# Joined changes to a two-layer scan, attention and expert kernel: scan order, gate transposes, the last attention's opening, the expert loop

## The chip, the cores and the metric

The kernel runs on all 8 cores of one Trainium2 chip. Two cores share one of the four sequences: both compute everything that needs the whole sequence, and each ends with its own half of the tokens. No data passes between cores while they run. The metric is the device time of the slowest core, in microseconds (us). On a core five engines work side by side, each on its own queue in the order in which it was written: PE (matmuls, results into PSUM banks), DVE (vector operations), ACT (activations and copies), POOL (vector operations on SBUF alone) and SP (which issues DMAs). They wait for each other through semaphores.

## The reference, cut to what matters

```python
x = L0_attn_u                                       # (4, 1024, 128)
h = layernorm(x) * (1 + ca) + sa
x = x + ga * scan(h)                                # 32 heads, state 64 x 64, rotated B and C
h = layernorm(x) * (1 + cb) + sb
gates = sigmoid(h @ w_gate)                         # (heads 8, tokens, experts 8)
gm = one_hot(argmax(gates)) * gates
values = einsum('bhne,ehdk,bnd->bhnk', gm, value_experts, h)
out = softmax_causal(q @ k.T * 8**-1) @ values
x = x + gb * einsum('bhne,ehkd,bhnk->bnd', gm, output_experts, out)
...
x = x + ga2 * attention_16_heads_causal(h)
h = layernorm(x) * (1 + cb2) + sb2
y = ln(h + attention_16_heads_of_8(h))              # queries of the core's own tokens
out = ln(y + sum_e w[:, e] * (relu(y @ W1[e] + b1[e]) @ W2[e] + b2[e]))   # w: the two best of 8
x = x + gb2 * out
```

## The kernel before

Activations lie transposed: 128 channels on the partitions, 1024 tokens along the free dimension. The stages follow one another: layer norm, scan, layer norm, gated attention ("moe" in the code, 4 pairs of heads), its output experts, layer norm, a second attention (8 pairs of heads), layer norm, a last attention of 16 heads of 8 (`ffn_*`), layer norm, the experts (`moe_pe`, `moe_act`, `moe_dve`), layer norm. There is no scheduler between code and engines. Each stage has one function for each engine, and the order of the calls in it is the order of the queue. `Steps` objects count a semaphore up and say what to wait for.

**The scan** takes 16 rounds, each a pair of heads over 8 chunks of 128 tokens. On ACT (`chunks` in `scan_act`) a round copies the transposed B out of PSUM in two halves (`btok`, line 950), copies the rotated C into a block-diagonal tile (`blocks`, line 964, two copies for each half, each of which waits for POOL's sum of that half, line 573), takes the exponentials of the decays (`pairs`, line 955; pairs(0) is called M0, pairs(1) M1) and computes the sines and cosines of the next round (`angles`, lines 917 to 920). On DVE (`scan_dve_chunks`) it carries the states from chunk to chunk (`state`, lines 1150 and 1152), multiplies decays and products (`weigh`, line 1136), and rotates B and C of the next round (`rotate`, lines 1113 and 1115). PE turns B in two halves (T0 and T1, line 734) with the first exponents' products (E0, lines 744 and 750) between them.

**The gates**: DVE computes for 64 pairs of token block and head the sigmoid over 8 experts, the largest (`g_m`), and a one-hot of the first largest (`gate_step`, lines 2009 to 2032). PE turns one-hot (64 rows) and largest (8 rows) to rows over tokens in float32 (`turn_pe`, lines 1988 and 1991), ACT copies both out of PSUM (`turn_act`, line 2000), and this stands in the middle of the written opening order `OPENING[True]` of the gated attention, at `turn0`, ahead of the second head's queries and keys (`qk0`). At the end of that attention the output stage loops over 4 pairs of heads: for each first a step that scales with the largest gate (e below 0, line 1634, `gwide`), then eight steps that mask with one row of the one-hot (line 1636, `wide`) and multiply with the expert's output matrix (line 1647).

**The last attention** multiplies queries and keys in three bfloat16 parts each: ACT brings k and q out of PSUM with their bias (`k_f`, `q_f`, lines 2197 and 2201), DVE casts them (high part), subtracts, casts the rest, subtracts (lines 2255 to 2264), and PE then selects heads with 0/1 matrices into padded rows (`projections`, line 2127, three matmuls each). There are four groups of four heads, g. The loop runs with g from -2: maxima of the scores (PE line 2141, DVE line 2276) run one group ahead of the attention itself, projections two groups. `ffn_jobs(g, u)` names the extra work at step u of 16. For g = -2 there is nothing else to do, so all six projections of group 0 stand one after the other.

**The experts**: for each of 8 experts two hidden matmuls (`hidden`, line 2315, float32, two passes each), the turned weights (`weights`, line 2322), DVE's product, two output matmuls (`outputs`, line 2329). The routing weights come from a chain of small DVE operations (lines 2378 to 2410) at whose end PE turns them (line 2341).

Of the kernel before, what the change touches and what calls it, by code (L numbers as in the profile page):

```python
# [16 lines left out]
ALU = mybir.AluOpType  # L17
# [24 lines left out]
FH, FD = 16, 8  # L42
NEG = -1.0e30
# [64 lines left out]
def adaln_kernel(nc, A, out, parts_dram):  # L108
# [5 lines left out]
    with ctx:  # L114
# [149 lines left out]
        g_m, g_p = cv.take(NT * 8), cv.take(NT * 8)  # L264

        hotT = Carve(arena[0:NE * 8], cv.at + NT * 8 * NE)
        hotT.at = cv.at
        g_e = cv.take(NT * 8, NE)
        hotT = hotT.take(T, dtype=BF16, parts=NE * 8)
# [4 lines left out]
        gT, gwide = (cv.take(*n, parts=P)[NE * 8:NE * 8 + 8] for n in ((T,), (4, P)))  # L274
# [89 lines left out]
        sb_act = steps("sb_act", ["T0", "C00", "C01", "T1", "M0", "silu", "M1", "C10", "C11", "M2", "M3"])  # L364
        sq_act = steps("sq_act", ["sq"])
        sb_dve = steps("sb_dve", ["H0", "H1", "Gm0", "H2", "H3", "H4", "Gm1", "Gm2", "u0", "H5", "H6", "Gm3", "u1"])
# [8 lines left out]
        gt_act = steps("gt_act", ["exp", "hot", "best"])  # L375
        gt_pool = steps("gt_pool", ["ones", "best", "wide0", "wide1", "wide2", "wide3"])
# [4 lines left out]
        fi_act = steps("fi_act", ["k", "racc", "q"])  # L381
        fi_dve = steps("fi_dve", ["h_half", "h_own", "x_half", "x_own"] + [f"{w}{k}" for w in "hrml" for k in range(2)] + ["V"])
# [20 lines left out]
        fh_pe = steps("fh_pe", ["h0", "h1", "wB"])  # L403
# [450 lines left out]
        def scan_act(act):  # L854
# [87 lines left out]
            def chunks(r, p, par, ahead, more=True):  # L942
# [24 lines left out]
                btok(0)  # L967
                blocks(0)
                btok(1)
                pairs(0)  # L970
# [157 lines left out]
        def scan_dve_chunks(dve, r, p, par, ahead):  # L1128
# [42 lines left out]
            if ahead:  # L1171
                rotate_b()
            state(4)
            weigh(1)
# [309 lines left out]
        def att_pe(pe, moe):  # L1484
# [137 lines left out]
            if moe:  # L1622
# [3 lines left out]
                for n in range(NOUT + 1):  # L1626
                    if n < NOUT:
# [3 lines left out]
                        for i, t in enumerate((slice(0, HALF), slice(HALF, T))):  # L1631
                            o = bank(2 + 2 * (n % 2) + i)
                            if e < 0:
                                last = mm(o, gwide[:, r], gT[:, t], start=True, stop=True)
                            else:
                                last = mm(o, wide[:, r, e], hotT[:, t], start=True, stop=True)  # L1636
# [121 lines left out]
        def att_pool(pool, moe):  # L1758

            S = mo if moe else at  # L1760
            if moe:
# [3 lines left out]
                best = slice(NE * 8, NE * 8 + 8)  # L1765
                pool.tensor_tensor(gwide.rearrange("r q (h k) -> r (q h) k", h=2),
                                   ident[best, best].unsqueeze(2).to_broadcast([8, 8, HD]),
                                   one_col[best].unsqueeze(2).to_broadcast([8, 8, HD]), ALU.mult
                                   ).then_inc(*gt_pool.step("best"))
                pool.wait_ge(*gt_pool.upto("best"))  # L1770
                for r in range(2):
                    rest_of_weights(pool, S, r)

# [205 lines left out]
        def turn_pe(pe):  # L1979

            pe.wait_ge(*gt_dve.upto("hot"))
            for at in (6, 7):
                _, name, r = TURNS[True]["turn", at, 0, None]
                if name:
                    pe.wait_ge(*mo.m_dve.upto(name, r))
            for c in range(NT):
                o = bank(6 + c // 4)[:, P * (c % 4):P * (c % 4) + P]
                mm(o[0:NE * 8], g_x[:, 8 * c:8 * c + 8].rearrange("t h e -> t (h e)"), ident, start=True, stop=True)
            for c in range(NT):
                o = bank(6 + c // 4)[:, P * (c % 4):P * (c % 4) + P]  # L1990
                last = mm(o[NE * 8:NE * 8 + 8], g_m[:, 8 * c:8 * c + 8], ident, start=True, stop=True, skip_group_check=True,
                          tile_position=(0, NE * 8))
            last.then_inc(*gt_pe.step("turned"))

        def turn_act(act):

            act.wait_ge(*gt_pe.upto("turned"))
            for step, dst, rows in (("hot", hotT, slice(0, NE * 8)), ("best", gT, slice(NE * 8, NE * 8 + 8))):
                for f in range(2):
                    last = act.activation(v2(dst)[f], bank(6 + f)[rows], ACT.Copy)  # L2000
                last.then_inc(*gt_act.step(step))
# [716 lines left out]
```

## Time and profile before

| | us |
|---|---|
| median of 3 runs | 1319.35 (1313.5 to 1322.06) |
| profiled execution, its own time | 1319.38 |
| its span, slowest core (core 5) | 1317.8 |
| spans of the other cores | 1303.2 to 1317.6 |
| scan rounds, about | 60 to 410 of the span |
| gates and opening of the gated attention, about | 427 to 472 |
| its output stage, about | 655 to 752 |
| last attention, about | 1083 to 1255 |
| experts, about | 1264 to 1307 |

The span runs from the first to the last instruction of a core; the time of the execution is 1.6 us longer. A timeline row gives start, duration, engine, line, operation, destination and sources with shapes, the number of instructions merged in it, and in brackets how long the engine sat idle before and what ended that.

### The profile page before, as it was taken

The numbers are of one execution on the slowest core, as the hardware profiler recorded it, in microseconds if no ns is written. First come the engines' busy times: TensorE is split into PE (matmuls) and PEld (weight loads), VectorE is DVE, ScalarE is ACT, GpSimd is POOL, SyncE is SP. The second block draws the span as 40 slices with busy tenths as digits, with TensorE's granted clock in tenths as the row PEclk, the third lists the DMA queues.
The fourth block names the chain that finished last, engine by engine and source line by source line (L and its number), as shares of the span: only waits on it lengthen the run. The fifth ranks groups of instructions, "written<-read, shape, count | busy, mean of one in ns | idle before, by whom it ended". The sixth has DMA issues, their size and how long they took to land.

```text
span 1317.8 us, 21105 instructions; the slowest of 8 cores (1303.2 to 1317.8 us)
## 1 busy us (share of the span) xinstructions
PE 1150.4 (87%) x5844; PEld 647.2 (49%) x5844; DVE 869.9 (66%) x1320; ACT 674.9 (51%) x940; POOL 619.8 (47%) x646
## 2 busy tenths in 40 slices
PE   5699999999996778989999869999999987898777
PEld 2277777777773545545423246555555432121133
DVE  4768887888873877878644466776777626677122
ACT  4666767676755433453400146666666422466622
POOL 7755565656552657768300007888777640000000
PEclk8889999999999889999989969999999886688969
DMA  5000000000001000100000000000000020000000
GB/s 177 8 2 4 3 4 3 3 3 3 3 3 42 1 0 22 52 2 1 1 16 28 16 6 8 7 3 6 7 7 1 1 78 0 1 1 1 1 1 8
DMA packets 8750, 17.62 MB, mean 13 GB/s; under 512 B 3200, under 2 KB 5120, under 8 KB 8128
## 3 DMA queue, kind: packets, MB, share of 16 engines
q1 hardware_dynamic: 8640, 16.27, 4.1%
q8 instruction: 54, 0.88, 0.3%
q14 instruction: 56, 0.46, 0.1%
HBM read 15.81 MB, written 0.46 MB: 12 GB/s over the span
## 4 chain that ended last, share of the span: by engine, by line
PE 56%; DVE 15%; ACT 12%; issue 11%; POOL 4%; DVEq 0%; DMA 0%; ACTq 0%; POOLq 0%; SPq 0%
PE PS L1592 6%; PE PS L1647 5%; PE PS L1544 4%; PE PS L1564 4%; PE PS L1565 3%; PE PS L2141 3%; PE PS L2163 2%; PE PS L683 2%; DVE arena L1113 2%; PE PS L2127 2%; PE PS L1604 2%; ACT arena L964 2%; PE PS L685 2%; PE PS L684 2%; DVE arena L1899 2%
## 5 line engine op out<-in xcount | busy, mean ns | idle before, releaser
L1737 ACT ACTIVATE arena<-PS 128x1024 f32<-128x1024 f32 (+3 forms) x192 | 124.1, 649 | 195.7 <-PE PS L1565 119.1
L1832 POOL TENSOR_TENSOR arena<-arena 128x896 f32<-128x896 f32 (+6 forms) x154 | 198.3, 1293 | 11.9 <-ACT arena L1737 11.4
L1899 DVE TENSOR_REDUCE arena<-PS 128x1 f32<-128x512 f32 (+3 forms) x288 | 146.8, 550 | 57.3 <-PE PS L1547 40.0
L1592 PE MATMUL PS<-arena 128*64 128x512 f32 (+3 forms) x576 | 114.8, 505 | 3.4 <-POOL arena L1813 2.5
L1564 PE MATMUL PS<-QA,KA 128*128 128x512 f32 (+3 forms) x288 | 112.7, 397 | 3.1 <-DVE QB L1867 2.9
L1813 POOL TENSOR_SCALAR_AFFINE_SELECT arena<-arena 128x128 f32<-128x128 f32 x128 | 47.1, 370 | 132.4 <-ACT arena L1737 132.2
L1544 PE MATMUL PS<-KA,QA 128*128 128x512 f32 (+3 forms) x288 | 97.6, 401 | 10.3 <-ACT QA L1708 5.5
L2276 DVE TENSOR_REDUCE arena<-PS 128x1 f32<-128x512 f32 x128 | 82.5, 685 | 34.2 <-PE PS L2141 33.0
L1565 PE MATMUL PS<-QB,KB 72*128 72x512 f32 (+3 forms) x288 | 102.1, 356 | 0.0
L2090 POOL TENSOR_TENSOR arena<-arena 128x512 f32<-128x512 f32 x4 | 5.1, 1268 | 180.1 <-ACT arena L2212 180.1
L558 POOL TENSOR_TENSOR arena<-arena 128x1024 f32<-128x1024 f32 x16 | 37.8, 2363 | 98.9 <-DVE arena L1115 98.9
L2231 ACT ACTIVATE arena<-PS 128x1024 f32<-128x1024 f32 x64 | 64.4, 1024 | 31.0 <-PE PS L2152 30.5
L1544 PEld LDWEIGHTS PS<-KA,QA 128*128 128x128 f32 x288 | 54.8, 199 | 46.3 <-issue 42.8
L1564 PEld LDWEIGHTS PS<-QA,KA 128*128 128x128 f32 x288 | 57.1, 198 | 41.0 <-issue 37.5
L1957 DVE TENSOR_TENSOR arena<-arena,PS 128x1024 f32<-128x1024 f32 x36 | 43.6, 1220 | 44.9 <-PE PS L1636 36.9
L761 PE MATMUL PS<-arena 128*128 128x256 f32 x256 | 69.8, 396 | 1.4 <-ACT arena L964 1.0
L1647 PE MATMUL PS<-arena 128*128 128x512 f32 x128 | 64.9, 632 | 3.9 <-DVE arena L1957 3.9
L2141 PE MATMUL PS<-arena,scan_w 64*128 64x512 bf16 x128 | 51.8, 472 | 16.9 <-DVE arena L2276 16.8
L1113 DVE SCALAR_TENSOR_TENSOR arena<-arena,small 128x1024 f32<-128x1024 f32 x32 | 53.5, 1672 | 9.3 <-PE PS L750 8.3
L1150 DVE SCALAR_TENSOR_TENSOR arena<-arena,PS 64x64 f32<-64x64 f32 x192 | 53.5, 279 | 8.3 <-PE PS L773 1.4
L1565 PEld LDWEIGHTS PS<-QB,KB 72*128 72x128 f32 x288 | 56.5, 196 | 4.4
L573 POOL TENSOR_TENSOR arena<-arena 128x512 f32<-128x512 f32 x32 | 40.0, 1271 | 37.7 <-DVE arena L1115 37.7
(343 smaller groups left out, 2765.9 us busy)
## 6 DMA issues: line engine op xcount, KB each, us to landing
scan_w<-in_proj SPq DMA_DIRECT2D x3, 1024.0 KB, 13.4
arena<-in_moe_v SPq DMA_DIRECT2D x4, 512.0 KB, 4.4
arena<-in_moe_out SPq DMA_DIRECT2D x4, 512.0 KB, 5.4
scan_w<-in_ffn_experts SPq DMA_DIRECT2D x1, 2048.0 KB, 11.3
scan_w<-in_scan_out SPq DMA_DIRECT2D x1, 1024.0 KB, 18.1
arena<-in_att_qk SPq DMA_DIRECT2D x8, 128.0 KB, 2.1
arena<-in_mod SPq DMA_DIRECT2D x1, 768.0 KB, 8.1
xT<-in_x SPq DMA_DIRECT2D x1, 512.0 KB, 4.6
```

Of the source, the lines that this page charges most:

```text
L761: last = mm(bank(5)[:, 2 * P * k:2 * P * k + 2 * P], Bro[par][:, P * c:P * c + P], Cblk[:, c].rearrange("n h t -> n (h t)"), start=True, s ...
L1113: dve.scalar_tensor_tensor(dst, BCn[k], cols[:, k, bass.ts(p, 1)], cos_t, ALU.add, ALU.mult).then_inc(*sa_dve.step(name + "1"))
L1544: last = mm(B[:, 0:k1 - k0], QA[:, par, h, P * i:P * i + P], KA[:, par, h, k0:k1], start=True, stop=not diag, skip_group_check=True)
L1564: mm(o, KA[:, par, h, P * j:P * j + P], QA[:, par, h, q0:q1], start=True, stop=False, skip_group_check=True)
L1565: last = mm(o, KB[0:KR, par, h, P * j:P * j + P], QB[0:KR, par, h, q0:q1], start=False, stop=not (diag and moe), skip_group_check=True)
L1592: last = mm(bank(i)[64 * h:64 * h + 64, q0 - HALF * i:q1 - HALF * i], V1[:, par, j, h, :], Pq[:, j % 2, h, q0:q1], start=(j == 0), stop=(j ...
L1647: last = mm(bank(i), wo_e[:, r % 2, e, :], v2(masked[:, e % 2, :])[i], start=(n == 2), stop=(n == NOUT), skip_group_check=True)
L1737: act.activation(Pq[:, j % 2, h, P * j:T], bank(2 + 2 * h, 2)[:, P * j:T], ACT.Exp).then_inc(*S.s_act.step(f"e{u}"))
L1832: pool.tensor_tensor(acc[:, h, P * j:T], acc[:, h, P * j:T], Pq[:, j % 2, h, P * j:T], ALU.add).then_inc(*S.s_pool.step(f"a{u}", r))
L1899: dve.tensor_reduce(dst, B[:, 0:n], AX.X, ALU.max).then_inc(*S.m_dve.step(name, r))
L2141: mm(bank(6 + h), Qs[g][a][row, P * i:P * i + P], v2(Ks[g][a])[f][row], start=True, stop=True, tile_position=(64 * h, 0)).then_inc(*fm_pe. ...
L2276: dve.tensor_reduce(mhalf[:, 2 * a + h, f, i:i + 1], bank(6 + h), AX.X, ALU.max).then_inc(*fm_dve.step(f"x{a}{n}{h}"))
```

## The change

Four parts.

1. Scan. On ACT `pairs(0)` and `btok(1)` go ahead of `blocks(0)`. On DVE `weigh(1)` goes ahead of `state(4)`.
2. Gates. The one-hot is written by DVE as bfloat16 into a tile of 88 columns for each token block, `chosen`; the largest gate is split by POOL into three bfloat16 parts (four small operations, waiting for `max`) in the other 24 columns. PE turns 8 blocks of 88 columns in bfloat16 in place of 8 of 64 and 8 of 8 in float32, after also waiting for POOL's last part, ACT copies 88 rows twice in place of 64 and 8 rows twice each, and the step with the largest gate multiplies a 24-row bfloat16 selector (two POOL operations in place of one) with the three parts.
3. Last attention's opening. ACT makes the high and middle parts of k and q, k first, and DVE subtracts; the bias of the residual on ACT and DVE's selection of the core's own x go behind. Of group 0's six projections the first three stay at g = -2, the other three go to steps 0, 1 and 2 of g = -1, behind that step's maxima.
4. Experts. Two experts' hidden matmuls are issued before PE waits for the routing weights, and from then on `hidden(e + 2)` follows `outputs(e)`.

```diff
-                blocks(0)
-                btok(1)
                 pairs(0)
+                btok(1)
+                blocks(0)
...
-            state(4)
             weigh(1)
+            state(4)
...
+                pool.wait_ge(*gt_dve.upto("max"))
+                pool.tensor_tensor(parts_of_best[0], by_chunk[0], one_col.unsqueeze(2).to_broadcast([P, NT, 8]), ALU.mult
+                                   ).then_inc(*gt_pool.step("part0"))
...
+                pool.tensor_tensor(parts_of_best[2], by_chunk[1], parts_of_best[1], ALU.subtract).then_inc(*gt_pool.step("part2"))
...
+            pe.wait_ge(*gt_pool.upto("part2"))
             for c in range(NT):
-                o = bank(6 + c // 4)[:, P * (c % 4):P * (c % 4) + P]
-                mm(o[0:NE * 8], g_x[:, 8 * c:8 * c + 8].rearrange("t h e -> t (h e)"), ident, start=True, stop=True)
...
+                last = mm(bank(6 + c // 4)[0:ROWS, P * (c % 4):P * (c % 4) + P], chosen[:, c], identb, start=True, stop=True)
...
-            for step, dst, rows in (("hot", hotT, slice(0, NE * 8)), ("best", gT, slice(NE * 8, NE * 8 + 8))):
-                for f in range(2):
-                    last = act.activation(v2(dst)[f], bank(6 + f)[rows], ACT.Copy)
+            for f in range(2):
+                last = act.activation(v2(hotT)[f], bank(6 + f)[0:ROWS], ACT.Copy)
...
-                                last = mm(o, gwide[:, r], gT[:, t], start=True, stop=True)
+                                last = mm(o, gwide[:, r], hotT[NE * 8:ROWS, t], start=True, stop=True)
...
+            if g == -1 and u < 3:
+                jobs.append((projections[3 + u], 0))
-            if u in PROJECT and g + 2 < 4:
+            if u in (PROJECT[:3] if g == -2 else PROJECT) and g + 2 < 4:
...
             hidden(0, 0)
+            hidden(1, 1)
             pe.wait_ge(*fg_dve.upto("w"))
...
                 if e + 1 < NE:
-                    hidden(e + 1, (e + 1) % 2)
                     weights(e + 1, (e + 1) % 2)
                 outputs(e, e % 2)
+                if e + 2 < NE:
+                    hidden(e + 2, e % 2)
```

ACT in one scan round before, from the first copy of B to the sine of the next round (`arena` is the SBUF region, `PS` PSUM):

```order
L950 ACTIVATE arena<-PS 128x512
L964 ACTIVATE arena<-arena 64x4x128 x2
L950 ACTIVATE arena<-PS 128x512
L955 ACTIVATE arena<-PS 128x512
L917 ACTIVATE arena<-arena 128x1024
```

and now, with lines numbered four higher:

```order
L954 ACTIVATE arena<-PS 128x512
L959 ACTIVATE arena<-PS 128x512
L954 ACTIVATE arena<-PS 128x512
L968 ACTIVATE arena<-arena 64x4x128 x2
L921 ACTIVATE arena<-arena 128x1024
```

The two copies that wait for POOL moved from the second place to the fourth; both PSUM reads stand ahead of them.

PE at the last attention's opening before, from q's product on (line 2127 a projection of three matmuls, line 2141 a maximum's product):

```order
L2100 MATMUL PS<-h_own,arena 128x512
L2102 MATMUL PS<-arena,hT 128x128 x8
L2127 MATMUL PS<-arena 128x512 x18
L2141 MATMUL PS<-arena,scan_w 128x512 x6
L2127 MATMUL PS<-arena 128x512 x3
```

and now (projections on line 2147, maxima's products on line 2161):

```order
L2120 MATMUL PS<-h_own,arena 128x512
L2122 MATMUL PS<-arena,hT 128x128 x8
L2147 MATMUL PS<-arena 128x512 x9
L2161 MATMUL PS<-arena,scan_w 128x512 x2
L2147 MATMUL PS<-arena 128x512 x3
...
L2147 MATMUL PS<-arena 128x512 x6
```

Nine of the eighteen matmuls went behind the first maxima, three to a step.

## Rows read from the trace of the kernel before

**Rows 1.** The page, part 4: shares of the chain that ended last, by engine.

```profile
PE 56%; DVE 15%; ACT 12%; issue 11%; POOL 4%; DVEq 0%; DMA 0%; ACTq 0%; POOLq 0%; SPq 0%
```

**Rows 2.** Timeline, one scan round, core 5: start, duration, engine, operation, [idle before].

```profile
268.61 1.15 ACT L920 ACTIVATE arena<-arena,half_pi 128x1024 f32<-128x1024 f32 x1
...
269.93 1.29 DVE L1113 SCALAR_TENSOR_TENSOR arena<-arena,small 128x1024 f32<-128x1024 f32 x1 [0.65 <-PE PS L750]
...
271.13 1.28 DVE L1115 SCALAR_TENSOR_TENSOR arena<-arena,small 128x1024 f32<-128x1024 f32 x1
...
271.98 0.60 ACT L955 ACTIVATE arena<-PS 128x512 f32<-128x512 f32 x1
...
279.14 2.22 DVE L1113 SCALAR_TENSOR_TENSOR arena<-arena,small 128x1024 f32<-128x1024 f32 x1
...
282.95 0.39 PE L750 MATMUL PS<-arena 128*128 128x128 bf16 x4
...
283.18 0.61 PE L734 MATMUL PS<-ident,arena 128*128 128x128 f32 x4
...
284.17 1.28 ACT L964 ACTIVATE arena<-arena 64x512 f32<-64x512 f32 x2 [1.96 <-POOL arena L573]
...
286.58 1.28 ACT L917 ACT_TABLE_LOAD   x1
```

**Rows 3.** Timeline, the gates' turn in the opening of the gated attention.

```profile
440.86 3.31 PE L1988 MATMUL PS<-ident,arena 128*64 128x128 f32 x16 [2.94 <-DVE arena L2028]
...
443.92 0.32 POOL L1795 TENSOR_TENSOR arena<-arena 128x64 f32<-128x64 f32 x1
...
444.50 0.68 DVE L1886 SCALAR_TENSOR_TENSOR QB<-PS,QA 64x512 fp32r<-64x512 f32 x1
...
446.11 2.17 ACT L2000 ACTIVATE arena<-PS 64x512 bf16<-64x512 f32 x4 [5.37 <-PE PS L1991]
...
447.36 0.39 PE L685 MATMUL PS<-h_hi,wqk_lo 128*128 128x512 f32 x1
...
448.30 0.59 ACT L1699 ACTIVATE KA<-PS 64x512 fp32r<-64x512 f32 x1
```

**Rows 4.** Timeline, output stage: a masking step and a step with the largest gate.

```profile
667.96 0.60 PE L1636 MATMUL PS<-arena 64*128 64x512 bf16 x2
...
680.20 1.98 PE L1634 MATMUL PS<-arena 8*128 8x512 f32 x4
```

**Rows 5.** Timeline, the last attention's opening and first maxima.

```profile
1087.47 1.11 ACT L2197 ACTIVATE arena<-PS,small 128x1024 f32<-128x1024 f32 x1 [3.99 <-PE PS L2097]
...
1090.85 1.82 DVE L2258 TENSOR_TENSOR arena<-arena 128x512 f32<-128x512 f32 x2
...
1095.48 6.20 PE L2127 MATMUL PS<-arena 128*128 128x512 bf16 x18 [4.34 <-DVE arena L2264]
...
1102.15 4.01 DVE L2276 TENSOR_REDUCE arena<-PS 128x1 f32<-128x512 f32 x6 [5.68 <-PE PS L2141]
...
1107.08 1.29 DVE L2276 TENSOR_REDUCE arena<-PS 128x1 f32<-128x512 f32 x2 [0.91 <-PE PS L2141]
...
1111.13 1.29 DVE L2276 TENSOR_REDUCE arena<-PS 128x1 f32<-128x512 f32 x2 [1.24 <-PE PS L2141]
```

**Rows 6.** Busy times by stretch, core 5: stretch, length, PE, PEld, DVE, ACT, POOL, granted clock.

```profile
1095.00:1101.60 6.60, 6.12 (x18) 2.18 (x18) 1.48 (x2) 3.26 (x5) 0.00 (x0) 0.65 0.00 0
...
1107.00:1130.00 23.00, 17.48 (x42) 3.60 (x42) 16.03 (x27) 3.48 (x6) 0.00 (x0) 0.50 0.00 1
```

**Rows 7.** Timeline, the experts' start.

```profile
1266.11 3.74 PE L2315 MATMUL PS<-arena,scan_w 128*128 128x512 f32 x4
...
1272.49 0.60 PE L2341 MATMUL PS<-ident,arena 128*8 128x128 f32 x4 [2.63 <-DVE arena L2410]
...
1275.88 3.78 PE L2315 MATMUL PS<-arena,scan_w 128*128 128x512 f32 x4
...
1280.14 1.88 PE L2329 MATMUL PS<-arena,scan_w 128*128 128x512 f32 x4
```

More of the change, by code:

```diff
@@ L42 @@
 FH, FD = 16, 8
+ROWS = NE * 8 + 3 * 8
 NEG = -1.0e30
@@ L273, in adaln_kernel @@
         cv.at = at_wide
-        gT, gwide = (cv.take(*n, parts=P)[NE * 8:NE * 8 + 8] for n in ((T,), (4, P)))
+        gwide = cv.take(4, P, dtype=BF16)[NE * 8:ROWS]
+        cv.at = at_wide + 2 * T
+        chosen = cv.take(NT, ROWS, dtype=BF16)
         cv.at = place + 4 * T + 2 * T + T + 8 * T
@@ L1172, in scan_dve_chunks @@
                 rotate_b()
+            weigh(1)
             state(4)
-            weigh(1)
             if ahead:
@@ L1764, in att_pool @@
                 pool.wait_ge(*gt_pool.upto("ones"))
[L1765 to L1769, printed above, removed]
+                best = slice(NE * 8, ROWS)
+                dst = gwide.rearrange("r q (h k) -> r (q h) k", h=2)
+                part = [ident[best, NE * 8 + 8 * n:NE * 8 + 8 * n + 8].unsqueeze(2).to_broadcast([24, 8, HD]) for n in range(3)]
+                pool.tensor_tensor(dst, part[0], part[1], ALU.add).then_inc(*gt_pool.step("best0"))
+                pool.wait_ge(*gt_pool.upto("best0"))
+                pool.tensor_tensor(dst, dst, part[2], ALU.add).then_inc(*gt_pool.step("best"))
                 pool.wait_ge(*gt_pool.upto("best"))
@@ L2197, in ffn_act @@
             act.activation(k_f, bank(2, 2), ACT.Identity, bias=col(vec_cols, 6)).then_inc(*fi_act.step("k"))
+            act.wait_ge(*fi_act.upto("k"))
+            act.activation(split[1][0], k_f, ACT.Copy).then_inc(*fi_act.step("h1"))
+            act.wait_ge(*fi_pe.upto("q"))
+            act.activation(q_f, bank(0), ACT.Identity, scale=FD ** -0.5, bias=col(vec_cols, 5)).then_inc(*fi_act.step("q"))
+            act.wait_ge(*fi_act.upto("q"))
+            act.activation(split[0][0], q_f, ACT.Copy).then_inc(*fi_act.step("h0"))
+            for k, src in ((1, k_f), (0, q_f)):
+                act.wait_ge(*fi_dve.upto(f"r{k}"))
+                act.activation(split[k][1], src, ACT.Copy).then_inc(*fi_act.step(f"m{k}"))
             act.wait_ge(*fi_dve.upto("h_own"))
             act.activation(racc, h_own, ACT.Identity, bias=col(vec_cols, 0)).then_inc(*fi_act.step("racc"))
-            act.wait_ge(*fi_pe.upto("q"))
-            act.activation(q_f, bank(0), ACT.Identity, scale=FD ** -0.5, bias=col(vec_cols, 5)).then_inc(*fi_act.step("q"))
             def bank1(g, u):
```

79 lines of the change are left out of this document (41 added, 38 removed).

## The prediction

> **What bounds the kernel now.** I read the chain of waits first: PE carries 56% of it, DVE 15%, ACT 12%, and 11% is issue [rows 1]. No engine bounds the whole; each of the four edits has to be priced in its own stage, from the wait that ends last there. So I went on to the timeline of each stage, and for one of them to the busy times by stretch, because the clock differs there.
>
> Scan: look for the ring that closes once a round. The cosine on ACT ends at 269.76 and DVE, idle for 0.65, starts to rotate B at 269.93 [rows 2]; from there DVE works almost without a gap to the rotation of C, whose sum on POOL releases ACT's two block copies at 284.17; behind these stand two PSUM copies, and only then, at 286.58, the table load in front of the next sines [rows 2]. So a round lasts as long as this ring, and what stands on ACT between 284.17 and 286.58 stands on it.
>
> Gates: PE turns for 5.2 us (440.86 until ACT starts at 446.11), ACT then copies until 448.28, and the first copy of the next keys starts at 448.30, though its product was done at 447.75 [rows 3]. Output stage: a step with the largest gate holds PE for 1.98 us, a masking step for 0.60 [rows 4], and PE has no gap there. Last attention: PE waits 4.34 us for DVE's last part, then issues 18 matmuls, and DVE's first reduction comes at 1102.15 [rows 5]. Experts: PE waits for the routing weights until 1272.49, and after them spends 1275.88 to 1280.14 on the second expert's hidden matmuls and weights before the first output [rows 7].
>
> **The change part by part.** The sum is made against the profiled execution, 1319.38 us (span 1317.8 and 1.6 around it), which is the median of the runs (1319.35) to 0.03.
>
> *Scan, 16 rounds.* E0 is done at 282.95 + 0.39 = 283.34 and T1 at 283.18 + 0.61 = 283.79, while ACT is idle for 1.96 us before 284.17 [rows 2]. So both PSUM copies, 0.60 each [rows 2], find room in that idle time: M0 from 283.5 (0.15 for the semaphore) to 284.1, T1's copy to 284.6, the block copies 284.5 to 285.8. The table load follows at 285.8 instead of 286.58: 0.8 us sooner. The block copies end 0.3 later than before (285.45), and PE's product of B and C reads them; but that product stands behind the states' product, which waits for T1's copy and now starts earlier, so I charge nothing. If that cover failed it would cost the 0.3. On DVE, weigh(1) now stands first behind the rotation of B, which ends at 272.41; its M1 is ready at 272.58 and a semaphore [rows 2], about 272.65. Before, a state step filled that time; now DVE stalls, with the state step and everything else of the round queued behind it: 0.2 us lost. Net 0.8 - 0.2 = 0.6 a round, and the ring closes over DVE and POOL with the rest shifted alike. 15 rounds prepare a successor: 8.9 us (15 x 0.59). Bounds: 0, if another wait is only just covered, and 12.0 (15 x 0.8), if the stall on M1 does not show. R6 and L6's loads on SP follow PE and move with it.
>
> *Gates, opening.* Eight bfloat16 matmuls take the place of 32 float32 passes; four of 128 columns take 0.39 [rows 2], so about 1 us replaces 5.2. PE reaches the maxima when DVE has the queries' remainder, at 445.18 instead of 445.9, and ACT's copies (two in place of four) are over long before 447. The keys' copy then starts 0.15 behind its product, which comes 0.7 sooner: 447.2 instead of 448.30, a gain of 1.1. Against it stand POOL's four operations of 128x64, 0.32 each [rows 3]. They need the largest gate and so lie beside DVE's next two steps, which read two SBUF tiles. They also hold back PE's turn if they are late: 4 x 0.32 and four semaphores are under 2 us, against four DVE steps until the one-hot, so they are not. What POOL does to DVE is shown in the scan: the same rotation takes 1.29 with POOL idle and 2.22 beside a POOL operation [rows 2]. In full measure that would be 4 x 0.32 = 1.3 lost; I take half, 0.6, since the two steps fill only part of the time. Net -0.5; bounds +0.2 and -1.1. POOL's second selector operation lies in its wait for ACT, long before.
> The Trainium skill says of this place (GPSIMD Engine Reference, 1. Specifications) that POOL's SBUF interfaces are shared with the vector engine and that they contend when a vector instruction has two SBUF inputs, as these two have. The 2.22 against 1.29 agrees; by this rule in full the term would be +0.2 instead of -0.5.
>
> *Output stage.* Four steps with the largest gate go from 1.98 to 0.60: 1.38 each [rows 4]. The first lies in a wait for the last normalization and gives nothing, the other three lie in PE's unbroken row: -4.1. Bounds: -4.4 (with a hand-over saved in each), and -2.4, if PE, idle for longer before the first masked products, returns at the lower clock for four more passes (4 x 0.43, the pitch of these passes at the full clock, 1.98 less the last one's drain, is also what the lower clock adds to each).
>
> *Last attention's opening.* ACT: k_f ends at 1087.47 + 1.11 = 1088.58 [rows 5], the high part of k by 1089.7, q_f by 1090.3, its high part by 1090.9 (0.60 for 512 columns). DVE's subtractions take 1.82 for 512 and 1024 columns [rows 5], so 1.2 and 0.6: k's done at 1091.0, q's at 1091.7; ACT's middle parts follow at 1092.1 and 1092.7, DVE's low parts at 1093.4 and 1094.0. PE starts at 1094.1 instead of 1095.48: 1.4 sooner.
> The Trainium skill advises against this (ScalarE: Activation LUTs, Rules for kernel authors): simple elementwise work belongs on the vector engine. By it the move would lose; copy by copy it does, but in the chain ACT's four copies run beside DVE's subtractions, and the sum of the steps above is shorter.
> Then nine matmuls instead of eighteen. At the lower clock a matmul is issued every 0.43; 18 took 6.20, part of them at the full clock [rows 5]. Nine end at 1098.0, q's copy at 1098.7, DVE's first reduction at 1099.3 instead of 1102.15. But the other nine come back between the maxima. Where a projection stands there, DVE waits 1.24 [rows 5], a pair without one 0.24: 1.0 for each at a granted clock of 0.50 [rows 6], that is at the lower level of 1.2 GHz. At the full level, where six reductions ran in 4.01 and the next waited 0.91 for its projection [rows 5], I take 0.4. Three projections, one of them beside another: step 3's first reduction, at 1107.08 before, comes at about 1105.1 at the full clock and 1108.2 at the lower (pairs 1.53 apart instead of 1.34). I take -1.0; bounds +1.1 and -2.0. The selection of the own x, two passes over 512 columns, lies in DVE's idle time from 1095 to 1099; the residual's bias on ACT likewise.
>
> *Experts.* From the first output on the order on PE is what it was, so this part is only the second expert's hidden matmuls leaving the stretch 1275.88 to 1280.14. 4 passes of 0.86 go ahead of the turn: the first four, from 1266.11, end at 1269.55, these at 1272.98, 0.5 past 1272.49 [rows 7]. The routing weights' turn is 0.5 later, and the first output comes at 1275.9 + 0.5 + 0.7 (the weights: before, the last hidden pass ended at 1279.66, with about 0.2 of drain, and the output came at 1280.14) = 1277.1 instead of 1280.14: -3.0. If the clock rises during the longer run, nothing is late and the first output waits only for DVE's product: 1275.8, -4.3. If PE then meets the outputs at the lower clock, -1.4 remains (four passes, 0.43 more each). I take -3.3.
>
> Sum: 8.9 + 0.5 + 4.1 + 1.0 + 3.3 = 17.8. 1319.4 - 17.8 = **1301.6 us**.
>
> **The rivals.** First, the scan does not follow: the 0.8 on ACT turns into waits of DVE or POOL. For it: POOL's overlap stretches the rotation of C to 2.22 [rows 2], so POOL's queue is nearly as long as DVE's. Against it: that queue starts with the rotation of B and moves with it. The rest alone is 8.9: 1310.5.
> Second, slower: the block copies, 0.3 later in every round, hold up PE's product and with it the first weighing, and DVE's stall on M1 adds its 0.2: 0.5 x 16 = +8.0. With the opening at the lower clock, +1.1, POOL's price in full, +0.2, and the low ends of the output stage (-2.4) and the experts (-1.4), that is +5.5: 1324.9. It decides from 0.16 us a round on, where these other terms (2.5) are used up. Against it: ACT is what DVE waits for before the rotation [rows 2].
> Third, the projections' half only changes place: the lower clock holds from 1099 on, and that part costs 1.1 instead of giving 1.0: 1303.7. It stays within the forecast's own range.
>
> **How the numbers follow.** Forecast 0.68, own range 1296 to 1306; the scan that does not follow 0.26, 1307 to 1314; slower 0.04; 0.02 for better than 1296. All high ends together would give 1319.4 - 23.8 = 1295.6; the low end is taken into the first rival, 1312. So the range is 1295 to 1312. A measurement of this kernel tells 1% (13 us) from no change; its runs lay 0.65% apart. Faster by over 1% means under 1306.2: 0.70. Within 1%: 0.26. Slower: 0.04.
>
> **What would show it.** In the changed profile: the table loads before the sines 0.6 us closer together from round to round than now, and DVE idle 0.2 before weigh(1); in the output stage 0.60 where 1.98 stood; PE's first projection about 6.6 us behind the start of k_f's copy (8.0 before), and step 3's first reduction 2 us sooner or 1 us later than before, by the granted clock there; the routing weights' turn directly behind eight hidden passes, and the first output 3 us sooner against it. The forecast is wrong if the round is as long as now, or if DVE's gates get longer by more than the turn gets shorter.

## The result, and the profile after

The changed kernel takes 1302.99 us in the median of 8 runs, the kernel before 1320.64 us in the median of its 8 runs: 17.65 us less. Two of the runs after and one of those before were slower ones, with some cores at a lower granted clock, and the ratio leaves them out: without them the medians are 1301.41 and 1319.35 us, 17.9 us apart. The ratio is 0.9865, its 95% interval 0.9829 to 0.9901, so the kernel is faster by a little over 1%. Measured once more beside a last version (below), the changed kernel has a ratio of 0.9877 (0.9838 to 0.9917).

The forecast was 1301.6 us and a gain of 17.8. The totals agree better than the steps behind them do. This table holds, for the two profiled executions, the time from one named instruction to another, as a mean over the cores without a long stretch at a granted clock of 0.81 (six of eight in each; before, cores 4 and 5 had one in the last attention, after, cores 0 and 1 one in the scan):

| stretch, from start to start unless said | before | after | difference | forecast |
|---|---|---|---|---|
| first table load of the scan | 47.5 | 49.3 | +1.8 | |
| first to last table load of the scan's sines | 324.1 | 313.3 | -10.8 | -8.9 |
| to the gates' sigmoid | 59.6 | 59.7 | +0.1 | |
| sigmoid to the keys of the next pair of heads | 43.8 | 43.4 | -0.4 | -0.5 |
| to the output stage's sums, then to its first products | 188.8 | 189.8 | +0.9 | |
| its products, to the end of the last | 88.4 | 84.1 | -4.4 | -4.1 |
| second attention, to k_f's copy | 332.6 | 332.2 | -0.4 | |
| k_f's copy to the end of the last reduction | 130.3 | 127.2 | -3.1 | -1.0 |
| to the routing weights' turn | 47.1 | 47.1 | 0 | |
| turn to the experts' first output | 7.9 | 3.4 | -4.5 | -3.3 |
| to the end | 37.8 | 37.7 | -0.1 | |
| span | 1307.9 | 1287.1 | -20.9 | -17.8 |

The second attention's row hides a spread that no part of the change touches: 327.8 to 341.1 us on these cores before and 326.7 to 339.1 after, so its difference of 0.4 is no finding. Four of five terms came out larger than forecast, three of them plainly. The measured gain is 3 us less than that of these cores: it is taken from the slowest core, and in both profiled executions this is one of the two left out here.

The chain's shares, which answer to [rows 1], are those of core 1, the slowest now:

```profile
PE 71%; DVE 12%; issue 7%; ACT 6%; POOL 3%; DMA 0%; DVEq 0%; ACTq 0%; POOLq 0%; SPq 0%
```

ACT's share fell from 12% to 6%. It was ACT's part of the scan that had carried it: between the first and the last table load in front of the sines, on core 5, the chain lay on ACT for 89 us of 323 before and lies there for 24 of 313 now (on core 2, 48 and 20). One scan round on core 5, answering to [rows 2] (lines now numbered four higher):

```profile
279.14 0.39 PE L754 MATMUL PS<-arena 128*128 128x128 bf16 x4
...
279.36 0.61 PE L738 MATMUL PS<-ident,arena 128*128 128x128 f32 x4
279.67 0.60 ACT L959 ACTIVATE arena<-PS 128x512 f32<-128x512 f32 x1 [1.31 <-PE PS L754]
...
280.17 0.59 ACT L954 ACTIVATE arena<-PS 128x512 f32<-128x512 f32 x1
...
280.64 1.27 ACT L968 ACTIVATE arena<-arena 64x512 f32<-64x512 f32 x2
...
281.94 1.28 ACT L921 ACT_TABLE_LOAD   x1
...
285.33 1.15 ACT L924 ACTIVATE arena<-arena,half_pi 128x1024 f32<-128x1024 f32 x1
...
286.65 1.28 DVE L1117 SCALAR_TENSOR_TENSOR arena<-arena,small 128x1024 f32<-128x1024 f32 x1 [0.88 <-ACT arena L924]
...
289.40 0.69 DVE L1140 TENSOR_TENSOR arena<-PS,arena 128x512 f32<-128x512 f32 x1 [0.27 <-ACT arena L959]
```

M0 (line 959) and T1's copy (line 954) stand where ACT was idle for 1.96 before; the table load follows the two block copies at once and comes 2.80 behind the start of E0's products, where it came 3.63 behind (282.95 to 286.58). DVE's stall in front of weigh(1) is the 0.27 in the last row.

The gates' turn on core 5, answering to [rows 3]:

```profile
430.22 0.81 POOL L1781 TENSOR_TENSOR arena<-arena,one_col 128x64 bf16<-128x64 f32 x1 [1.47 <-DVE arena L2038]
...
430.97 0.69 DVE L2042 TENSOR_TENSOR arena<-arena,prio 128x512 f32<-128x512 f32 x1
431.16 0.66 POOL L1784 TENSOR_TENSOR arena<-arena 128x64 f32<-128x64 f32 x1
...
431.97 0.29 POOL L1786 TENSOR_TENSOR arena<-arena,one_col 128x64 bf16<-128x64 f32 x1
...
433.51 0.61 PE L2005 MATMUL PS<-identb,arena 128*88 128x128 bf16 x8 [2.31 <-DVE arena L2046]
...
437.99 0.45 PE L1548 MATMUL PS<-KA,QA 128*128 128x128 f32 x1 [3.86 <-DVE QB L1903]
...
441.27 0.59 ACT L1703 ACTIVATE KA<-PS 64x512 fp32r<-64x512 f32 x1 [5.97 <-PE PS L689]
```

The turn takes 0.61 instead of 5.2, and then PE waits 3.86 for DVE. From its first maximum's product at 437.99 to the keys' copy it now takes 3.28; before, it was 2.36 (445.94 to 448.30). PE's busy time and granted clock in the stretch in between (the columns of [rows 6]):

```profile
438.00:441.00 3.00, 3.00 (x11) 2.52 (x12) 1.95 (x5) 0.00 (x0) 2.71 (x5) 0.50 0.00 0
```

A granted clock of 0.50 is the lower level: PE comes back from its wait at 1.2 GHz. The output stage on core 5, answering to [rows 4]:

```profile
657.07 1.01 PE L1640 MATMUL PS<-arena 64*128 64x512 bf16 x2 [3.52 <-DVE arena L1974]
...
677.22 0.60 PE L1638 MATMUL PS<-arena 24*128 24x512 bf16 x2
677.75 1.98 PE L1651 MATMUL PS<-arena 128*128 128x512 f32 x4
```

The step with the largest gate takes 0.60, as a masking step does. The last attention's opening on core 5, answering to [rows 5]:

```profile
1078.25 1.11 ACT L2217 ACTIVATE arena<-PS,small 128x1024 f32<-128x1024 f32 x1 [3.14 <-PE PS L2117]
1079.45 1.06 ACT L2219 ACTIVATE arena<-arena 128x1024 bf16<-128x1024 f32 x1
...
1080.61 1.99 DVE L2283 TENSOR_TENSOR arena<-arena 128x1024 f32<-128x1024 f32 x2 [3.92 <-ACT arena L2219]
...
1083.09 1.83 DVE L2286 TENSOR_TENSOR arena<-arena 128x1024 bf16<-128x1024 f32 x2 [0.48 <-ACT arena L2226]
...
1085.06 2.75 PE L2147 MATMUL PS<-arena 128*128 128x512 bf16 x9 [3.52 <-DVE arena L2286]
...
1089.45 1.29 DVE L2299 TENSOR_REDUCE arena<-PS 128x1 f32<-128x512 f32 x2 [2.16 <-PE PS L2161]
...
1095.32 2.61 DVE L2299 TENSOR_REDUCE arena<-PS 128x1 f32<-128x512 f32 x4 [0.53 <-PE PS L2161]
```

From k_f's copy (0) PE's first projection comes at 6.81 (8.01 before), the first reduction at 11.20 (14.68), step 3's first at 17.07 (19.61). And the experts' start, answering to [rows 7]:

```profile
1246.58 5.48 PE L2338 MATMUL PS<-arena,scan_w 128*128 128x512 f32 x8
...
1253.13 0.60 PE L2365 MATMUL PS<-ident,arena 128*8 128x128 f32 x4 [1.08 <-DVE arena L2435]
...
1256.51 1.95 PE L2352 MATMUL PS<-arena,scan_w 128*128 128x512 f32 x4 [0.29 <-DVE arena L2448]
```

Eight hidden passes take 5.48 and end 1.08 ahead of the turn; the first output comes 3.38 behind the turn, where it came 7.65 behind.

### The profile page after: what moved, and what is told of

The parts are those of the page before. It is cut to its first block, busy times and chain, and to the rows that moved or that the text cites. A ratio compares the mean times of both kernels' runs of the same rounds, so it can differ in the third digit from the quotient of the medians.

```text
span 1302.4 us, 21051 instructions; the slowest of 8 cores (1277.6 to 1302.4 us)
## 1 busy us (share of the span) xinstructions
PE 1143.9 (88%) x5812; PEld 657.9 (51%) x5812; DVE 860.8 (66%) x1316; ACT 675.0 (52%) x942; POOL 623.0 (48%) x651
## 4 chain that ended last, share of the span: by engine, by line
PE 71%; DVE 12%; issue 7%; ACT 6%; POOL 3%; DMA 0%; DVEq 0%; ACTq 0%; POOLq 0%; SPq 0%
PE PS L1596 6%; PE PS L1651 5%; PE PS L1548 5%; PE PS L765 4%; PE PS L1568 4%; PE PS L1569 3%; PE PS L687 3%; PE PS L689 3%; PE PS L688 3%; PE PS L2161 2%; PE PS L824 2%; PE PS L802 2%; PE PS L2183 2%; PE PS L1608 2%; DVE arena L1101 2%
## 5 line engine op out<-in xcount | busy, mean ns | idle before, releaser
L562 POOL TENSOR_TENSOR arena<-arena 128x1024 f32<-128x1024 f32 x16 | 37.8, 2365 | 96.0 <-DVE arena L1119 96.0
L2258 ACT ACTIVATE arena<-PS 128x1024 f32<-128x1024 f32 x64 | 64.4, 1024 | 26.6 <-PE PS L2172 26.5
L765 PE MATMUL PS<-arena 128*128 128x256 f32 x256 | 74.1, 416 | 2.8 <-DVE arena L1154 0.9
L959 ACT ACTIVATE arena<-PS 128x512 f32<-128x512 f32 x64 | 38.0, 594 | 64.7 <-PE PS L754 31.9
L1974 DVE TENSOR_TENSOR arena<-arena,PS 128x1024 f32<-128x1024 f32 x36 | 43.6, 1220 | 40.8 <-PE PS L1640 37.0
L2161 PE MATMUL PS<-arena,scan_w 64*128 64x512 bf16 x128 | 47.0, 430 | 17.1 <-DVE arena L2299 15.9
L1900 DVE TENSOR_TENSOR KA<-PS,KA 64x512 fp32r<-64x512 f32 x48 | 33.3, 694 | 38.6 <-ACT KA L1703 37.6
```

Of the source, the lines that this page charges most:

```text
L765: last = mm(bank(5)[:, 2 * P * k:2 * P * k + 2 * P], Bro[par][:, P * c:P * c + P], Cblk[:, c].rearrange("n h t -> n (h t)"), start=True, s ...
L2161: mm(bank(6 + h), Qs[g][a][row, P * i:P * i + P], v2(Ks[g][a])[f][row], start=True, stop=True, tile_position=(64 * h, 0)).then_inc(*fm_pe. ...
L2258: act.activation(P4[:, k % 2, 2 * a:2 * a + 2].rearrange("p a t -> p (a t)"), bank(2 + 2 * a, 2), ACT.Exp).then_inc(*fa_act.step(f"e{u}"))
```

## The experiments

Distances named here are read on all eight cores, from the start of one instruction to that of another; where a single number stands, it is their median.

**1 and 2. The scan's two halves apart.** ACT's new order alone, on the kernel before (the first lines of the change's diff):

> The kernel before with ACT's new order in the scan alone (DVE still state(4), then weigh(1)). Read: the distance between two table loads in front of the sines in the steady rounds; 21.38 us before, 20.66 with both parts. Theory of the prediction (ACT's copies give 0.8, the DVE swap costs 0.2 by its stall): 20.5 to 20.6 without the swap, thus shorter than with both parts. Rival (the swap is what lets the gain through, since weigh(1) releases PE and POOL): 20.9 to 21.3, longer than with both.

DVE's swap of `state(4)` and `weigh(1)` alone, on the kernel before:

> The kernel before with the DVE swap alone (weigh(1) ahead of state(4); ACT's order as before). Theory of the prediction: DVE stalls 0.2 on the second exponential in front of weigh(1) and gets nothing for it: round 21.5 to 21.6 against 21.38. Rival (PE and POOL get their product earlier and the stall is made good): 21.2 or less; or no change, 21.38.

Two table loads in front of the sines, one round apart, on core 5: of the first kernel,

```profile
299.62 1.28 ACT L917 ACT_TABLE_LOAD   x1
...
320.16 1.28 ACT L917 ACT_TABLE_LOAD   x1
```

and of the second:

```profile
299.91 1.28 ACT L917 ACT_TABLE_LOAD   x1
...
321.38 1.28 ACT L917 ACT_TABLE_LOAD   x1
```

The rounds last 20.54 and 21.47, with the cores' medians within 0.04, against 21.38 before and 20.66 with both. ACT's order gives 0.84 a round, and DVE's swap costs 0.09 alone and 0.12 beside it. Both halves have the sign that the prediction gave them (0.8 won, 0.2 lost), and the rival (the swap lets the gain through) is out: the scan is better without the swap.

**3. The turn five times over.** The changed kernel, with PE kept busy in its wait by the same eight matmuls:

```diff
-            for c in range(NT):
+            for c in list(range(NT)) * 5:
                 last = mm(bank(6 + c // 4)[0:ROWS, P * (c % 4):P * (c % 4) + P], chosen[:, c], identb, start=True, stop=True)
```

> The changed kernel, with the gates' eight bfloat16 turns issued five times over into the same place, so that PE is busy for some 3 us where it now waits 3.9 us for DVE. Read on all cores: from the first maximum's product to the second head's keys' copy on ACT (2.36 before, 3.29 changed) and from the sigmoid's first step to that copy (16.8 before, 17.06 changed on the cores with the 1.62 us step). Theory (the shorter turn leaves PE idle and the next products run at 1.2 GHz, which gives back the 0.7 that the turn had won): the granted clock at the maxima is higher, 3.29 falls to 2.4 or less, 17.06 to 16.2 or less, though PE does more work. Rival (the copy waits for DVE, ACT or POOL): 3.3 and 17.0 or more stay.

On core 2, the longer turn, the first maximum's product, the keys' copy:

```profile
433.26 3.67 PE L2005 MATMUL PS<-identb,arena 128*88 128x128 bf16 x40 [2.32 <-DVE arena L2046]
...
437.74 0.30 PE L1548 MATMUL PS<-KA,QA 128*128 128x128 f32 x1 [0.81 <-DVE QB L1903]
...
439.61 0.59 ACT L1703 ACTIVATE KA<-PS 64x512 fp32r<-64x512 f32 x1 [1.51 <-PE PS L689]
```

and PE's granted clock behind the first maximum:

```profile
437.80:440.80 3.00, 3.00 (x16) 2.29 (x16) 2.24 (x6) 1.47 (x3) 2.71 (x5) 1.00 0.02 5
```

With more work on PE the copy comes earlier, and by how much goes with the granted clock in the 3 us behind the maximum: 1.87 behind it on three cores (clock 1.00), 2.6 on two (0.75), 2.95 on two (0.56) and 3.29 on core 4 (0.50), where it was 3.29 on all eight. Core 4 had the same extra work and waited only 0.88, and won nothing:

```profile
436.30:439.30 3.00, 2.96 (x10) 2.54 (x11) 2.00 (x5) 0.34 (x1) 2.71 (x5) 0.50 0.02 5
```

So the lower clock behind PE's wait, and not the wait by itself, is what gave the shorter turn's gain back, and extra work does not keep the clock up on every core. The sigmoid's first step takes 0.96 to 1.62 from core to core, whatever the kernel. Counted from its end, the copy comes at 14.75 in the median instead of 15.44, and at 14.03 on the three cores at 1.00; the next pair's keys come at 40.8 instead of 42.1. On the two cores with the long step the copy came at 16.7 from the sigmoid's start, not at the 16.2 of the theory: their clock was 0.56.

**4. The casts alone.** The changed kernel with all six projections back at g = -2:

```diff
-            if g == -1 and u < 3:
-                jobs.append((projections[3 + u], 0))
-            if u in (PROJECT[:3] if g == -2 else PROJECT) and g + 2 < 4:
+            if u in PROJECT and g + 2 < 4:
```

> The changed kernel with all six projections of group 0 back at g = -2: of the last attention's opening only ACT's casts remain. Read from the start of k_f's copy, medians of the cores: first projection 8.0 before, 6.8 changed; first reduction 14.2 and 11.2; seventh reduction (step 3) 18.4 and 16.9; thirteenth (step 6) 24.1 and 21.3; last reduction's end 130.4 and 127.4. Theory of the prediction (the casts give 1.4, the move of the projections 2.9 at the front and takes back up to all of it): first projection 6.8, first reduction 13.0, thirteenth 22.8, the end 129.0 to 129.2. Rival (it is the move that gives the 3 us, because PE then keeps its full clock for longer; the casts' 1.2 are lost to a lower clock): the end at 130 or more.

On core 4, the projections and the first reductions, k_f's copy having begun at 1076.35:

```profile
1083.17 4.04 PE L2145 MATMUL PS<-arena 128*128 128x512 bf16 x18 [3.44 <-DVE arena L2284]
...
1087.64 3.92 DVE L2297 TENSOR_REDUCE arena<-PS 128x1 f32<-128x512 f32 x6 [2.23 <-PE PS L2159]
```

The first reduction comes at 11.29 on seven cores (12.98 on one), the thirteenth at 21.3, the last ends at 127.5. The first projection (6.8) is as the theory had it; everything behind it is not. The 18 matmuls, 6.20 in [rows 5], take 4.04 here: PE begins them at the full clock, 1.00 in the 3.5 us from 6.5 on. On the core with 12.98 it was 0.68, and the end came at 129.3. So the casts alone bring the end as far forward (130.4 to 127.5) as both edits do (127.4), and the rival, that the move gives it, falls too.

**5. The move alone,** on the kernel before, with the same two lines of `ffn_jobs` as the change:

> The kernel before with only the projections moved (three of group 0's six behind the first maxima; DVE still casts). From the start of k_f's copy, medians of the cores: first projection 8.0, first reduction 14.2, thirteenth reduction 24.1, end of the last 130.4 in the kernel before; 6.8, 11.2, 21.3 and 127.4 in the changed one; 6.8, 11.3, 21.2 and 127.5 with the casts alone. Theory after that run (the casts alone give the 3 us, the move only shifts the same matmuls): first reduction 2 to 3 earlier than before, 11.2 to 12.2, but the thirteenth 23.5 to 24.1 and the end 129.7 to 130.4. Rival (the move is worth as much, and the two only don't add up): the thirteenth 21.5 to 22.5, the end 127.5 to 128.5.

Four cores had a stretch at 0.81 in this attention; on the other four the first reduction came at 13.1 to 13.2, the thirteenth at 22.6 to 23.8, the end at 127.8 to 129.5. The first reduction is later than the theory said, and the end is nearer to the rival: the move alone gives 1 to 2.6 us, and the two edits don't add up.

**6 and 7. Useful work in the gates' wait.** The changed kernel, with one token moved in the opening order:

```diff
-                "g00 g10 g20 g30 g40 g50 g60 g70 V01 qk1 dup1 twice1 V11 turn0 x100 x110 x141 x150 qk0 "
+                "g00 g10 g20 g30 g40 g50 g60 g70 V01 qk1 dup1 twice1 V11 turn0 qk0 x100 x110 x141 x150 "
```

> The changed kernel with one token moved in the written opening order: the second head's queries and keys (qk0) stand straight behind the gates' turn, ahead of the first head's four maxima, where PE now waits 3.9 us for DVE. Read on all cores from the sigmoid's start: the second head's keys' copy 16.9 (median) changed, the next pair's 43.6. Theory (PE's idle time is free and the clock is kept up by useful work): the keys' copy at 11 to 13, the next pair's keys 1.5 to 3 earlier, 40.6 to 42.1. Rival (DVE is the bound there: it takes four more steps ahead of the first maxima, so these are 2.8 later): the next pair's 43 to 45.

and with `twice0` moved ahead as well:

> As e6_keys_early, with the doubling of the second head's queries (twice0, on ACT) moved ahead of the four maxima as well. Theory: the same as e6 on DVE and PE, and ACT's doubling 1 earlier; the next pair's keys at 40.5 to 42 from the sigmoid's start. Rival: no difference from e6, since ACT has nothing else to do there.

On core 4 of the first, where PE now goes on from the turn at once:

```profile
431.81 0.61 PE L2005 MATMUL PS<-identb,arena 128*88 128x128 bf16 x8 [2.26 <-DVE arena L2046]
432.23 0.48 PE L687 MATMUL PS<-h_hi,wqk_hi 128*128 128x512 f32 x1
...
433.62 0.59 ACT L1703 ACTIVATE KA<-PS 64x512 fp32r<-64x512 f32 x1
```

The keys' copy stands 11.1 behind the sigmoid (16.9), the next pair's keys 40.3 in the one and 40.4 in the other (43.7): 3.4 us, above the range that the theory gave, and nothing more from `twice0`. The delay that the rival named did come: DVE's first maximum stands 15.3 behind the end of the sigmoid's first step instead of 12.8. But the four steps that now stand ahead of it are then done, and DVE no longer waits for the second head's keys between its maxima, so the rival's price is out. The theory's other half, that this work keeps the clock up, was not borne out: in the 3 us behind the first maximum's product the granted clock was 0.50 to 0.61 on seven of eight cores. The gain is the moved work, not the clock.

**8 and 11. PE kept busy ahead of the projections.** In both kernels, the sixteen V matmuls issued twice over:

```diff
-            for c in range(NT):
+            for c in list(range(NT)) * 2:
                 last = mm(bank(4, 2)[:, P * c:P * c + P], hT[:, P * c:P * c + P], wv_f, start=True, stop=True)
```

On the changed kernel:

> The changed kernel, with the sixteen V matmuls of the last attention's opening issued twice over into the same place: 2 us more work for PE in the 3.8 us in which it waits for the casts. From the start of k_f's copy: first reduction 10.35 on two cores and 11.2 to 11.7 on six in the changed kernel; end of the last reduction 126.2 on the two and 127.0 to 127.7 on the six. Theory (the difference between the two groups is the clock with which PE comes back from its wait): 10.35 on most cores, the granted clock 1.00 there, the end near 126.2. Rival (the clock falls at its own time whatever PE does, or V's later end holds up DVE): 11.2 or more on most cores as now.

First reduction 10.35 on six cores and 10.8 on two, which had a granted clock of 0.81 there; the end 124.3 to 126.8 on the six. In the last version below, with the same edit, it is 10.34 or 10.35 on all eight. Without the edit, five profiles with the same opening have it at 10.35 on 19 of 40 cores (two of eight in the first), and none of the 19 is among the four that had 0.81 there. On the kernel before:

> The kernel before, with the sixteen V matmuls of the last attention's opening issued twice over and nothing else: DVE still casts and all six projections stand at g = -2, but PE waits some 2.5 us for them instead of 4.3 to 4.8. From the start of k_f's copy, before: first projection 8.05, first reduction 14.21, thirteenth 24.09, end 130.4. Theory (of the casts' 2.9 us only 1.2 come from the shorter chain, 1.7 from the clock with which PE starts the projections): first projection as before, 8.0 to 8.1, first reduction 12.5 (8.05 + the 4.47 that it takes with the casts alone), thirteenth 22.4, end about 128.7. Rival (the casts themselves give all): 14.2 and 130.4 stay.

This missed. Seven cores stay at 13.8 to 14.2, and one, core 6, comes at 12.45 and ends at 128.66, as the theory had it. Busy times by stretch (the columns of [rows 6]) from 6.5 to 10 behind k_f's copy: on core 0,

```profile
1092.40:1095.90 3.50, 1.71 (x5) 0.79 (x7) 2.56 (x3) 0.69 (x1) 0.00 (x0) 0.79 0.00 0
```

and on core 6:

```profile
1088.25:1091.75 3.50, 1.80 (x9) 0.98 (x11) 2.48 (x3) 1.11 (x2) 0.00 (x0) 1.00 0.00 0
```

The 1.7 us between the two groups of cores go with the granted clock. But doubled V matmuls keep it up only in the changed kernel, where PE then waits 1.74 for the projections (core 3 of the last version), and not before, where it still waits 3.01 on core 0. Nor is the wait alone the cause: core 6 waited 3.87 and came back at 1.00. There the clock had stood at 1.00 from k_f's copy on, and on core 0 it had been at 0.63 in the stretch around that copy.

**9 and 10. What the runs point to, together.** The changed kernel without DVE's swap, with `qk0` behind `turn0`, and with V twice over; beside it the changed kernel again, on the same chip:

> What the runs so far point to, together: the changed kernel without the DVE swap in the scan (state(4) again ahead of weigh(1)), with the second head's queries and keys straight behind the gates' turn, and with the V matmuls of the last attention issued twice over. From the runs before: the steady round 20.54 instead of 20.66 (15 x 0.12 = 1.8), the next pair's keys 40.3 instead of 43.7 behind the sigmoid's start (3.4), the end of the last reduction 126.2 instead of 127.4 behind k_f's copy (1.2): 6.4 us less than the changed kernel, about 1296.6 where that has 1303, and a ratio to the kernel before of about 0.982. If the gains are taken back later (a stage behind that starts at another point of the clock), 0.985 to 0.987 as the changed kernel.

> The changed kernel once more, on the same chip as e9_joined, so that the two are measured against the same runs of the kernel before. 0.983 to 0.990 is expected by every theory; it shows how well the two can be told apart.

The ratio is 0.9804 (0.9773 to 0.9834), 1289.18 us in the median of six runs, against 0.9877 (0.9838 to 0.9917), 1296.88 us, for the changed kernel: the intervals don't meet. By the ratios the gain is about 9.6 us, by the medians 7.7, where 6.4 were expected. The round is 20.54, the next pair's keys stand at 40.4, the last reduction ends at 125.6.

**12. The experts' part alone,** on the kernel before (the last part of the diff above):

> The kernel before with the experts' part alone. From the routing weights' end on DVE to their turn on PE 0.15 before and changed; from that turn to the first output 7.81 before, 3.38 changed. By the prediction's sum (the second expert's passes at the lower clock make the turn 0.5 late): 0.65 and 4.1. By its other bound (the clock rises during the longer run of hidden passes and nothing is late): 0.15 and 3.4 on every core, as in the changed kernel, and so 4.3 to 4.4 less. Rival (part of that gain comes from the earlier parts' other phase): between 3.4 and 7.8, unequal over the cores.

On core 4, the eight hidden passes, the turn and the first output:

```profile
1255.03 5.51 PE L2316 MATMUL PS<-arena,scan_w 128*128 128x512 f32 x8
...
1261.39 0.60 PE L2343 MATMUL PS<-ident,arena 128*8 128x128 f32 x4 [0.85 <-DVE arena L2413]
...
1264.77 1.95 PE L2330 MATMUL PS<-arena,scan_w 128*128 128x512 f32 x4 [0.29 <-DVE arena L2426]
```

The turn stands 0.15 behind the weights and the first output 3.38 behind the turn, on all eight cores. The part is worth 4.4 to 4.5 by itself, and its other bound is the one that holds.

## Why the prediction was right, and where it was not

The time and its sign came out as forecast, but of its five terms only the output stage's was right in step and size.

*Scan, 8.9 forecast, 10.8 found.* The mechanism is the predicted one: the ring closed over ACT, the copies fit into its idle time, and DVE stalls on M1. [Rows 2] puts DVE's wait of 0.65 down to PE's line 750, which ended at 269.81, 0.05 behind the cosine; the code lets DVE wait there for the cosine, as the prediction read it, and the changed kernel's row names ACT. ACT's 0.8 is 0.84 and the stall's 0.2 a loss of 0.12, so a steady round gains 0.72 and not 0.59. The first rival, that the scan does not follow, needed a round as long as before. What the prediction had wrong is where the ring closes afterwards: not over DVE and POOL, but by the profile's chain on core 5 over PE, with 214 us of the scan's 313 (66 of 323 before), DVE 41 and POOL 3.

*Gates' opening, -0.5 forecast, -0.4 found in the table and a loss over more profiles.* Right was that PE reaches the maxima 0.7 sooner: in the median 12.15 behind the end of the sigmoid's first step, instead of 12.90. The step that failed is that the keys' copy follows 0.15 behind a product that comes 0.7 sooner: the product was priced at the clock that it had before. On all 32 cores of four profiles with this opening the copy comes 3.29 behind the first maximum's product; on 48 cores of six profiles with the old one 1.89 or 2.36. Run 3 shows the clock to be the cause. At the full clock the predicted step does hold: there the copy comes 1.87 behind the product. Wrong too was POOL's price of 0.6. DVE's steps beside POOL took 0.69, as the steps without it did; POOL's own first two took 0.81 and 0.66, where a POOL operation of that shape took 0.32 [rows 3] and its third, beside a step of DVE with one input, 0.29. By the rule of the Trainium skill (GPSIMD Engine Reference, 1. Specifications) the two contend when DVE reads two SBUF tiles, and they did, but here POOL paid for it; in the scan it is DVE, with 2.22 in place of 1.29 [rows 2]. Over all these profiles the stretch from the sigmoid to the next pair's keys is 1.0 longer with the change (43.78 against 42.76 in the mean, of which a longer first step makes 0.05), outside the bounds given for this term.

*Output stage, -4.1 forecast, -4.4 found in its products.* Three steps of 1.98 became 0.60, each 1.38 less, from one pair of heads to the next 21.24 instead of 22.62. Some of it is lost ahead of them, in the way that the lower bound named: from the start of the stage's sums (products with a matrix of ones) to its first products it takes 8.26 at a granted clock of 0.76 to 0.96 and 9.5 to 9.96 at 0.53 to 0.71. The first was so on 20 of 48 cores with the old step and on 9 of 64 with the new one, in the mean 9.16 and 9.57: 0.4 lost, and a net gain near 4.0. No run changes this part alone.

*Last attention's opening, -1.0 forecast, -3.1 found.* The front was right: the first projection 1.2 sooner (1.4 said), the first reduction at 11.24 instead of 14.21 (2.9 said). The step that failed is the bill for the nine projections that come back between the maxima, 1.8 us, with the stretch behind step 3 put at nothing. At step 3 the gain is still 1.6; then, from there to step 6, the same reductions take 4.3 at a granted clock of 1.00 on five cores (4.51 at 0.85 on three) instead of 5.58 at 0.50, and the end keeps 3.0. The price at the full level had been read from a stretch that was not at it: the six reductions of [rows 5], on core 5, ran at 0.81 (the columns of [rows 6]):

```profile
1099.00:1105.80 6.80, 5.16 (x18) 1.56 (x17) 3.50 (x6) 2.57 (x4) 0.00 (x0) 0.81 0.00 0
```

Nor is it the sum of two edits, as the prediction built it: the casts alone give 2.9 (run 4), the move alone 1 to 2.6 (run 5), both together 3.0, and with the casts alone it is the clock with which PE meets 18 matmuls that gives 1.7 of 2.9. The Trainium skill (ScalarE: Activation LUTs, Rules for kernel authors) puts relu, max, min, add and mul on VectorE and not on ScalarE, and the prediction carried that over to casts. Taken one by one the trace agrees: ACT's casts of 1024 and 512 columns took 1.06 and 0.63, where DVE's two took 1.03 together. In the chain it was outweighed as forecast: the first projection comes 1.2 sooner. Why the clock falls on some cores and not on others at this place stays open after run 11.

*Experts, -3.3 forecast, -4.5 found.* The mis-sized term is "0.5 past 1272.49": the sum had 6.9 for the eight passes (from 1266.11 to 1272.98), all at the lower clock. On five cores they took 5.4 to 5.5, at a granted clock of 0.66 to 0.68; on the other three 6.6 to 6.7, at 0.55 to 0.56. Even on these, where PE goes from the passes to the turn without a wait, the turn was not late: it stood 0.15 behind the weights on all eight cores. That nothing is late was the outer bound of the term.

That the total fits is partly luck. The terms fell short of these cores' gain by 3 us together, and the slowest core of the profiled execution after had lost more to a stretch at 0.81 than that of before: cores 0 and 1 took 327.0 and 329.8 for the scan where the others took 312.7 to 314.1, while before cores 4 and 5 took 138.4 and 137.8 from k_f's copy to the last reduction where the others took 130.0 to 130.6.

## What to carry to other kernels

Price a shorter stage with the wait that it leaves behind it: where PE comes back from a longer wait, its next products may run at half the clock and take the gain back. Fill such a wait with work that is due anyway (3.4 us from one moved token). When an edit has two halves, measure each alone; here one of the scan's halves cost, and the opening's two gave 2.9 and up to 2.6 us apart but only 3.0 together.

## What the runs showed of the hardware

PE's work can shorten a kernel by being more: eight matmuls issued five times over brought the copy behind them 0.7 us forward in the median of the cores and 1.4 on three, and with sixteen issued twice the first reduction came at 10.35 on all 14 cores that were not at 0.81 there, against 19 of 36 without the edit.

A granted clock of 0.81 came in 8 of the 14 profiles, for 83 to 120 us without a break, always on two neighbouring cores together (0 and 1, 2 and 3, 4 and 5, 6 and 7), in the scan's first rounds or in the last attention. A scan round takes about 23.67 there instead of 20.66. On core 1 of the changed kernel two table loads stand so far apart:

```profile
98.91 1.28 ACT L921 ACT_TABLE_LOAD   x1
...
122.57 1.28 ACT L921 ACT_TABLE_LOAD   x1
```

The Trainium skill (TensorE: Matmul & The Clock Gate, Part 1) has a peak-current limit that takes a whole die to 13/16 of 2.4 GHz. The level agrees (13/16 is 0.8125); that it takes a whole die is not what this profile shows, since cores 2 and 3 stood at 1.00 in the same rounds, at 20.6 to 20.9 each.
